# Second-layer router: two wide products over the high half of x, and an add on VectorE

## What was changed

The low half of the router's weights is no longer moved over a second load of x4_hi. For each tile of tokens one matmul moves the high and the low weights side by side, 32 columns, over x4_hi; a second one moves the 16 high columns over x4_lo and adds to the first 16 results. The bank holds 4 x 32 results per partition in place of 4 x 16. VectorE copies the 16 results of x4_hi by the low weights into a new tile lg1 in SBUF, and adds the other 16 from the bank; the later steps read the logits from lg1 rather than from the bank. The two operations join the counted chain, so COMB_STEPS is 22.

```diff
-COMB_STEPS = 20
+COMB_STEPS = 22
...
+        lg1 = sb("lg1", t_e)
...
                     for t in range(NT):
-                        last = three_passes(ps[:, ROUTE, E1 * t:E1 * (t + 1)], (x4_hi[:, tile(t)], x4_lo[:, tile(t)]),
-                                            (w_rt[:, 0], w_rt[:, 1]))
+                        c = 2 * E1 * t
+                        pe.matmul(ps[:, ROUTE, c:c + 2 * E1], x4_hi[:, tile(t)], w_rt[:].rearrange("p a e -> p (a e)"),
+                                  start=True, stop=False, skip_group_check=True)
+                        last = pe.matmul(ps[:, ROUTE, c:c + E1], x4_lo[:, tile(t)], w_rt[:, 0],
+                                         start=False, stop=True, skip_group_check=True)
                     last.then_inc(s_lg, 1)
...
-                logits = ps[:, ROUTE, 0:NT * E1].rearrange("p (t e) -> p t e", e=E1)
+                parts = ps[:, ROUTE, 0:2 * NT * E1].rearrange("p (t a e) -> p t a e", a=2, e=E1)
+                logits = lg1[:]
                 wait(dve, s_lg, f, 1, 1, NB)
+                then(dve.tensor_copy(lg1[:], parts[:, :, 1, :]))
+                then(dve.tensor_tensor(lg1[:], parts[:, :, 0, :], lg1[:], ALU.add))
                 then(dve.tensor_reduce(top[0][:], logits, AX.X, ALU.max))
```

## The computation

```python
def _L1_ffn_ref(x, router_w, wg_r, wu_r, wd_r, wg_s, wu_s, wd_s):
    flat = x.reshape(-1, orig_shape[-1])
    ...
    logits = (flat @ router_w).astype(jnp.float32)
    probs = jax.nn.softmax(logits, axis=-1)
    weights, indices = jax.lax.top_k(probs, TOP_K)
    weights = weights / (weights.sum(axis=-1, keepdims=True) + 1e-09)
    comb = jnp.sum(jax.nn.one_hot(indices, N_ROUTED, dtype=x.dtype) * weights[..., None], axis=1)
    g = jnp.einsum('td,edm->tem', flat, wg_r)
    u = jnp.einsum('td,edm->tem', flat, wu_r)
    h = jax.nn.silu(g) * u
    h = h * comb[:, :, None]
    out = out + jnp.einsum('tem,emd->td', h, wd_r)
```

## The kernel as it stood

| | |
|---|---|
| time, median of 3 runs | 1950.65 us (1946.62 to 1953.77) |
| the profiled execution: its own time, its span | 1951.27 us, 1949.6 us |
| TensorE matmuls busy | 1803.8 us, 93% of the span |
| TensorE weight loads busy | 1335.4 us, 68% |
| VectorE busy | 1352.3 us, 69% |
| ScalarE busy | 987.9 us, 51% |
| GpSimd busy | 653.8 us, 34% |
| mean granted clock of TensorE | 0.977 of full speed |

### Profiler output for the unedited kernel

One profiled execution on the slowest core, in us unless ns is written; L12 is line 12 of the kernel. 1 busy time (PEld: TensorE's weight loads), 2 busy tenths in 40 slices (PEclk: granted clock), 3 DMA queues, 4 the chain that ended last, 5 costly groups with the idle time before them and its releaser, 6 DMA issues. The chain is left out here.

```text
span 1949.6 us, 41857 instructions
## 1 busy us (share of the span) xinstructions
PE 1803.8 (93%) x11984; PEld 1335.4 (68%) x11984; DVE 1352.3 (69%) x3306; ACT 987.9 (51%) x1887; POOL 653.8 (34%) x825
## 2 busy tenths in 40 slices
PE   4999999999999999968999679999999999999996
PEld 2566556565566556547899657777777777777775
DVE  6888888888888888748544346666666666666654
ACT  1555555555555555535444345555555555555552
POOL 3222222222222222217666533333333333333311
PEclk9999999999999999979999879999999999999997
DMA  3562111222222222205533300000000000000000
GB/s 99 156 199 61 55 54 55 63 65 65 65 61 61 63 65 65 91 11 185 168 93 90 105 6 12 12 11 11 7 9 11 11 11 11 11 11 11 11 6 12
DMA packets 106336, 105.53 MB, mean 54 GB/s; under 512 B 13576, under 2 KB 76424, under 8 KB 106024
## 3 DMA queue, kind: packets, MB, share of 16 engines
q1 hardware_dynamic: 102184, 96.44, 16.8%
q0 software_dynamic: 4096, 8.40, 1.4%
HBM read 58.58 MB, written 46.14 MB: 54 GB/s over the span
## 5 line engine op out<-in xcount | busy, mean ns | idle before, releaser
L523 ACT ACTIVATE probs<-ps_b 128x512 f32<-128x512 f32 (+1 forms) x704 | 364.1, 561 | 348.0 <-PE ps_b L336 341.2
L639 DVE TENSOR_REDUCE neg_part<-ps_a 128x4 f32<-128x512 f32 x640 | 407.9, 685 | 30.6 <-PE ps_a L315 29.0
L778 POOL TENSOR_SCALAR_AFFINE_SELECT probs<-probs 128x512 f32<-128x512 f32 x256 | 163.8, 640 | 567.0 <-ACT probs L523 567.0
L315 PE MATMUL ps_a<-k_z,q_pk 128*128 128x512 f32 x640 | 314.4, 494 | 10.4 <-DVE neg_part L639 10.4
L336 PE MATMUL ps_b<-q_max,k_z 128*128 128x512 f32 (+3 forms) x1024 | 287.2, 335 | 6.5 <-ACT probs L523 5.8
L336 PEld LDWEIGHTS ps_b<-q_max,k_z 128*128 128x128 f32 x1024 | 182.7, 189 | 72.2 <-ACT probs L523 51.3
L352 PE MATMUL ps_o<-probs,v_pk 128*32 128x512 f32 (+3 forms) x2048 | 191.8, 446 | 0.0
L315 PEld LDWEIGHTS ps_a<-k_z,q_pk 128*128 128x128 f32 x640 | 123.0, 192 | 52.2 <-DVE neg_part L639 34.1
L1513 PE MATMUL ps<-xn,phi_k 128*128 128x130 f32 x1024 | 118.5, 276 | 0.0
L1513 PEld LDWEIGHTS ps<-xn,phi_k 128*128 128x128 f32 x1024 | 116.0, 191 | 0.1
L1397 POOL TENSOR_TENSOR qn_lo<-phi_q,qn_hi 128x512 fp32r<-128x512 f32 x64 | 93.8, 1479 | 62.9 <-ACT qn_hi L1611 61.7
(11 more groups left out here) (287 smaller groups left out, 3993.8 us busy)
## 6 DMA issues: line engine op xcount, KB each, us to landing
k_z<-k_scratch SPq DMA_DIRECT2D x256, 48.0 KB
q_pk<-q_scratch SPq DMA_DIRECT2D x256, 48.0 KB
k_scratch<-kq_hi SPq DMA_DIRECT2D x32, 256.0 KB, 2.9
q_scratch<-kq_hi SPq DMA_DIRECT2D x32, 256.0 KB, 3.4
x_sorted<-zeros SPq DMA_DIRECT2D x12, 512.0 KB, 4.8
x_in<-x_sorted SPq DMA_DIRECT2D x24, 256.0 KB, 2.8
y_sorted<-y_go SPq DMA_DIRECT2D x24, 256.0 KB, 2.4
k_scratch<-kq_lo SPq DMA_DIRECT2D x16, 256.0 KB, 2.9
```

Source lines behind the costliest of these rows:

```text
L315: pe.matmul(bank, q_pk[:, ga, s * P:(s + 1) * P], k_z[:, ga, :, kb * P:(kb + 1) * P], start=kb > s, stop=True, skip_group_check=True).then ...
L523: act.activation(probs[:, s % 2, h0:h0 + heads, 0:n], ps_b[score_bank(B_BANKS, UNITS, g, u)][:, 0:heads * n].rearrange("p (h c) -> p h c", ...
L639: dve.tensor_reduce(neg_part[:, ga % 2, s, :, kb], ps_a[score_bank(A_BANKS, BLOCKS, ga, k)][:].rearrange("p (h c) -> p h c", h=GH), AX.X, ...
L778: pool.affine_select(out=diag, in_=diag, compare_op=ALU.is_ge, fill=0.0, base=0, pattern=[[0, GH], [-1, P]], channel_multiplier=1).then_in ...
```

## Forecast, written ahead of the run

The prediction took TensorE to bound the kernel where the change acts: 15 passes x 0.44 us plus 0.3 us in the last make 6.9 us (0.35%), from 1950.65 to 1943.7 us, 80% range 1938.5 to 1950.5.

## Measured

New time over old: 0.9961, so close to no change.

The changed kernel takes 1941.65 us (median of 13 runs, 1938.78 to 1945.05); the one before, over 13 runs of its own beside them, 1950.65 us (1946.02 to 1956.45). The ratio of the two is put at 0.9961 with a 95% interval of 0.9950 to 0.9972: 0.39% less, or 7.6 us, and between 5.5 and 9.8 us by the interval. It is not the ratio of the two medians, which lie 9.0 us apart. The sum in the prediction was 6.9 us.

A forecast was written before the change was run, and what follows sets the result against it.

The forecast's parts named there:

- The sum in the prediction: Whole kernel: 15 passes at 0.44 us plus 0.3 us in the last pass, 6.9 us or 0.35% less.
- That TensorE limits the pass, and that nothing takes the gain up: Middle pass, second layer: TensorE busy 47.95 of 49.40 us; no idle time near the router swallows the 0.44 us.
- That 32 columns hide behind a load as 16 do: Router matmuls: weight loads set the pace, 0.10 to 0.11 us each, so 32 moving columns cost nothing extra.
- That VectorE's copy and add lie off the path in 15 passes: Routing-weight chain: two operations add some 0.5 us, within 1.85 us of slack; over 1.3 us remain.
- 0.3 was forecast: Last pass: a third of the router's 2.51 us, less VectorE's 0.5 us, gives back 0.3 us.
- The term of a pass: Router in each of 15 passes: four matmuls with their loads removed, 4 x 0.11 = 0.44 us less TensorE time.
- The rival, a slower kernel near 1958 us: Wide matmuls stretched, later routing weights delay TensorE: 0.5 us lost a pass; slower by over 0.5% got chance 0.05.

## Review

### Why the prediction was right

The forecast was 1943.7 us with a range of 1938.5 to 1950.5; the measured time is 1941.65 us, against 1950.65 us for the kernel before.

**The main cause is the weight loads that the change removes**, four in each pass, each with its matmul. That the two together were paid for is shown by runs; that the load sets their price is argued from rows, below. The trace charges a router matmul of 16 or 32 columns 0.11 us, from its start to the next start, and each comes with a load of 128x128 weights. With one of three loads per tile of tokens gone, and its matmul, the router takes 0.81 us in place of 1.25, and the pass of the second layer 48.96 us in place of 49.42. Fifteen passes at 0.46 us and 0.35 us in the last make 7.3 us; the runs say 7.6 us (5.5 to 9.8). With four more loads and their matmuls taken out, the pass fell by another 0.46 us to 48.50, and the kernel took 1937.05 us (4 runs) against 1945.10 for the changed one on the same chip.

Every run that removed a load removed a matmul too, so a fixed price of 0.11 us for each matmul, with the load for nothing, would fit those runs as well. The trace of the changed kernel holds rows that speak against it. The first layer has four matmuls that move 32 columns over 128x128 weights, a load before each, as the router has, but in bf16; and the second layer has 32 matmuls of 128 columns over weights of 64 columns, in f32. The lines with LDWEIGHTS are the loads, of the bf16 group and of the router (shortest, median and longest in ns):

```profile
174.64 0.25 PE L407 MATMUL ps_m<-chosen,ones_b 128*128 x4
L407 PEld LDWEIGHTS ps_m<-chosen,ones_b x4: 94/95/99, 174.6 to 174.7; 128*128 128x128 bf16 x4
L1499 PEld LDWEIGHTS ps<-w_rt,x_hi x4: 187/192/193, 1575.9 to 1576.7; 128*128 128x128 f32 x4
1543.35 1.97 PE L1552 MATMUL ps<-w_vo,gt_sb 128*64 128x128 f32 x32
1545.25 0.50 PE L1428 MATMUL ps<-x_hi,w_gate 128*128 128x512 f32 x1
```

The four bf16 matmuls fill 0.25 us together where one of them is recorded with 0.18, so they start 0.02 to 0.03 us apart, and their loads are recorded with half the length of the router's. The 32 matmuls over narrower weights take 1.90 us (1543.35 to 1545.25), 0.06 us each. A matmul with its load therefore has no fixed price of 0.11 us, and by the matmuls of 130 columns that keep the router's pace (64 in 7.17 us) the moved columns don't set it either; what is left is the load of 128 columns in f32. This is argued from rows and not from a run of its own. A fixed price that held for f32 matmuls alone would be met only by the second group, whose narrow weights go to two halves of the array by turns, so that two of them may overlap.

**That TensorE limits the pass, and that nothing takes the gain up** was said from its 47.95 busy us of 49.40 at the full clock, and held: all that the router gave up (0.44 us) came off the pass. TensorE's waits that are left in the pass (1.0 us for a silu of ScalarE, 0.2 us for VectorE) are as long after as before, so they moved up with the rest.

**That 32 columns hide behind a load as 16 do** was inferred from products of 130 columns that keep the same pace. The trace of the changed kernel shows it directly: starts at 1576.20, 1576.31, 1576.42 and 1576.53 us, whether the matmul is wide or narrow. The Trainium skill, page "TensorE: Matmul & The Clock Gate", section "LDWEIGHTS (loading the stationary operand)", gives the time of a load as P / 1.2 ns, P being its columns; for 128 that is 107 ns, an estimate. The pace of 0.11 us in this case's f32 rows at the full clock agrees. At a granted clock of 0.50 it does not: there 12 router matmuls took 2.51 us and 8 took 1.66, 0.21 us each, and the measurement decides.

**That VectorE's copy and add lie off the path in 15 passes** held. They take 0.51 us, as forecast, and 1.29 us of slack remain before TensorE asks for the weights (a little over 1.3 were forecast; VectorE, still busy with other work, began the chain 0.38 us earlier and not 0.44). With the two operations alone put into the old kernel the pass was 49.40 us, not longer than before; with the wide matmuls and neither copy nor add it was 48.97, not shorter than with the operations. Only the last pass pays for them: TensorE waits 5.72 us for the routing weights there in place of 5.21, against 0.85 us that the shorter router gives back at half the clock, which leaves 0.35 us (0.3 was forecast).

**The term of a pass was a little small.** A pass lost 0.46 us and not 0.44. The router's own 0.44 us are in the windows; the 0.02 us besides are too small to be assigned from rows of 0.01 us.

**The rival, a slower kernel near 1958 us, did not occur**: it wanted the wide matmul to be stretched by its columns and the later routing weights to hold TensorE up, and neither is in the trace.

**The two medians differ by 9.0 us, 1.7 us more than the passes explain.** Their cause was not shown; the ratio's interval holds the 7.3 us without them. Two things vary from profile to profile. In six profiles, of kernels that are the same up to the second layer's router, the first addition of the attention to the residual in that layer lies anywhere from 1172.63 to 1180.41 us. And the return of TensorE's clock in the last pass moves the end by 1.4 us in two profiles of one kernel. The two profiled executions show both: 1949.6 and 1943.2 us, 6.4 us apart, are 7.0 us less from the first to the last such addition and 1.6 us less from there to the last addition to the residual (33.71 and 32.11 us; 0.35 is the router's, and the rest goes with the earlier return of the clock), against 2.2 us more before the first. The forecast lay within 2.1 us of the measured median partly by luck, as the median of the changed kernel was 1941.65 us in one series and 1945.10 in the other; that the passes came out as forecast was not luck.

### What to carry to other kernels

Where f32 matmuls over 128x128 weights move few columns, as here (16 and 32, and still 130), count their weight loads, not their columns: put side by side everything that is to be moved over the same weights, and let an engine with slack add the parts. With bf16 weights, whose matmuls started 0.02 to 0.03 us apart here, a load less would bring far less. Before the addition is given to another engine, read the slack between the end of its chain and the instruction that asks for it, and look for passes without that slack, as the first or last turn of a pipeline. For a gain of some tenths of a per cent, read the length of one pass over twelve passes from one recurring instruction: it was 48.96 and 48.97 us in two profiles of the changed kernel, whose median time moved by 3.5 us between two series.

### What the runs showed of the hardware that was not expected

TensorE's granted clock fell from full to 0.50 in the last pass: in the changed kernel it waited 4.88 us for VectorE there, and four transposes took 0.66 us ahead of that wait and 1.09 us behind it. The clock came back to full at a point that differs between runs of one kernel: with the routing weights' arrival as the start, the window from 3.5 to 6.5 us was at 0.97 in one profile and at 0.50 in the other. From the last addition of the attention to the residual to that of the experts' output it took 32.11 us in the first and 33.47 us in the second, so 1.4 us hang on it. The Trainium skill, page "TensorE: Matmul & The Clock Gate", section "What's actually happening", says that one kernel can show a different number of slow matmuls at its start from run to run; these two profiles show the same of the last pass.

The spacing of small matmuls with a load before each went by the type: 0.11 us with f32 weights of 128x128 at the full clock, 0.02 to 0.03 us with bf16 weights of that size.
